# Transposes of unscaled streams in every tile, one square root less in the opening, warming matmuls and an earlier table load

## The chip, the cores and the metric

One core of a Trainium2 chip runs the whole program in one launch. The metric is the device time of that program in microseconds (us). Three runs of the kernel before gave 932.78, 935.88 and 938.04 us, median 935.88.

## The reference, cut to what matters

Input `x` is 2 x 1024 tokens of 512 features. Two blocks follow each other; each is wrapped in a norm before, a norm after and a residual.

```python
x = x + layernorm(attn(layernorm(x)))        # attn: rmsnorm, Mamba-2 scan, rmsnorm, gated MLP (1792 hidden)
x = x + layernorm(ffn(layernorm(x)))         # x between the two is called x1 below

def ffn(x):                                  # 4 streams of 128 features
    x_norm = x * rsqrt(mean(x * x) + 1.19e-7)
    H_res  = sinkhorn_log(x_norm @ W_res.T + base)      # 4x4 per token, 50 iterations
    H_pre, H_post = softmax(x_norm @ W_pre.T + ..), softmax(x_norm @ W_post.T + ..)
    y = (streams weighted by H_pre) @ W_branch
    return H_res mixed streams + y spread by H_post
```

## The kernel before, in words

The 2048 tokens are cut into 8 tiles of 256 tokens (`NA` = 8, `TA` = 256), each tile into 2 blocks of 128 (`CA` = 2). The program has two phases, each a block of five instruction streams, one per engine, ordered by hand with semaphores.

**Phase one** does the first norm, the projection into the scan, the scan, and the output projection, tile by tile, with the MLP's first gate products at its end. Its opening is: VectorE takes the statistics of tile 0 (`ln_stats`, `ln_moments`, lines 724 to 735). GpSimd turns them into two scales per token (`ln_scales`, L396): `rstd`, the root of the first norm, and `rr`, the root of the first norm and of the RMS norm behind it in one; it is a chain of seven instructions, each waiting for the one before, two of them the power -0.5. VectorE scales the tile (`rms_out`, L746), TensorE transposes it (`u_transpose`, L1052), ScalarE rounds it (`u_high`, L496), VectorE forms the remainder (`u_low`, L755), and TensorE projects it (`in_proj`, L1065) in five pairs of 24 matmuls. The weights are rounded on ScalarE (`win_high`) and their remainders formed on VectorE (`win_low`) in between. After that a `dt` chain on VectorE (`dt_chain`, L793) waits for a small transpose on TensorE (`dt_transpose`, L1100) that stands behind the third pair.

**Phase two** runs the MLP in 112 beats (8 tiles of 14 slices of 128 hidden features; `begins(w)`, L1412, is the planned start of beat w, 4.4 us apart after the first 13). In a beat TensorE does the down product of the slice before, the gate product of the next slice and its up product; VectorE multiplies gate and up, ScalarE rounds. The second block's work is laid into the gaps by a planner: Python generators in VectorE's stream (`advance`, L2044) keep a planned clock `now[0]`, put each step's VectorE instructions out in the order of that clock, and enter due times (`due[kind, b]`) from which the streams of TensorE, ScalarE, GpSimd and the DMA queue pick their instructions in order. `LAST` is the planned end of the beats. `tensor_slot` and `scalar_slot` (L1468, L1471) round a due time up to a place in the beat. Of the planner's three lists, `chains` (the Sinkhorn loops and softmaxes, one small instruction at a time) go before `front` and `wide`, except that the last tile's front goes first of all; a chain may issue again 0.235 us after its last instruction, and an instruction counts 0.112 us.

For each tile m the second block goes: `mlp_out` and `x1_sum` (x1, its statistics), `x1_scales` on GpSimd (L2187: eight instructions, roots `xr` for the norm and `xbx` for norm and RMS norm together), `streams` (L1692: VectorE scales x1 in place), transposes of the scaled streams on TensorE (`stream_transpose`, L2476, waits for `xn_ready`), a copy on ScalarE (`tr_copy`), logits on TensorE (`stream_logits`), `logits` and `mixer_inputs` on VectorE, three exponentials on ScalarE (`exps`, L2327), then `sinkhorn` (L1819: 50 iterations of six dependent instructions on VectorE) and `softmax`, `x_pre`, and the mixing of the two blocks with their norms (`mix_stats`, `mix_norm`, `final`). A Sinkhorn loop lasts longer than a tile, so two or three loops are under way at once. They are called u5, u6 and u7 below, after their tile.

The last tile already has another order (`last_front`, L1585): its transposes read x1 as it is (`b in LATE`), `xq` for its logit scale is one VectorE instruction, GpSimd's part is `last_x1_scales` (L2219), and its streams are scaled either before the logits or, put on `wide`, after them (L1674). `WARM` (L1410) is the planned spacing of its logits.

Of the kernel before, what the change touches and what calls it, by code (L numbers as in the profile page):

```python
# [25 lines left out]
P = 128  # L26
# [69 lines left out]
def mamba_mlp_mhc(nc, x, w_in, w_dt, conv_w, conv_b, w_out, gate_w, up_w, down_w, ln_w,  # L96
# [9 lines left out]
    with ExitStack() as whole:  # L106
# [69 lines left out]
        with ExitStack() as st:  # L176
# [131 lines left out]
            with nc.Block() as block:  # L308
# [54 lines left out]
                def _(pool):  # L363
# [32 lines left out]
                    def ln_scales(m):  # L396

                        s = Steps(pool, scales, 7)
# [314 lines left out]
                def _(dve):  # L713
# [23 lines left out]
                    def ln_out(m, q):  # L737

                        if not (isinstance(m, int) and m <= 1):
                            dve.wait_ge(h_ready, (m - 1) * CA)  # L740
                        dve.wait_ge(scales, m * 7 + 7)
                        for t in range(CA):
                            v.tensor_scalar(h0[:, q, t, :], x_t[:, q, t, :], mom[:, t, 0:1], rstd[:, t:t + 1],
                                            ALU.subtract, ALU.mult).then_inc(h0_ready, 1)

                    def rms_out(m, q):  # L746

                        dve.wait_ge(scales, m * 7 + 7)
# [300 lines left out]
                def _(pe):  # L1049
# [136 lines left out]

                    pe.wait_ge(su_g, SU_G)
# [58 lines left out]
        with ExitStack() as st:  # L1246
# [18 lines left out]
            shiftc = sb(st, "shiftc", [P, 1])  # L1265
            NBLK = TOK // P
# [143 lines left out]
            WARM = (1.75,)  # L1410
# [60 lines left out]
            def scalar_slot(t):  # L1471
                if t > LAST:
                    return t
# [6 lines left out]
            with nc.Block() as block:  # L1480

                @block.vector
                def _(dve):
# [75 lines left out]
                    def x1_sum(m):  # L1559
# [4 lines left out]
                        for t in range(CA):  # L1564
# [3 lines left out]
                            yield 0.59  # L1568
                        due["load h", m + 1] = now[0]
                        if m > 0:  # L1570
                            dve.wait_ge(mom_x, m * CA)
# [6 lines left out]
                        v.memset(idles[:, 1:2], 0.0)  # L1578
                        for t in range(CA):
# [3 lines left out]
                        yield 0.25  # L1583

                    def last_front():  # L1585
# [29 lines left out]
                        def x1_stats(t):  # L1615
                            b = first + t
                            dve.wait_ge(mom_x, m * CA)
# [29 lines left out]
                        dve.wait_ge(mom_x, NBLK)  # L1647
                        v.tensor_scalar(xq[:, first:first + CA], xm[:, first:first + CA, 1], 1.0 + EPS_MHC, EPS_MHC * EPS,
                                        ALU.mult, ALU.add).then_inc(mom_x, 1)
                        due["last x1 scales", m] = now[0] + 0.1  # L1650
# [23 lines left out]
                        scaled = due["last x1 scales", m] + 2.0  # L1674
# [10 lines left out]
                    def bank_session(t, kind, b):  # L1685
                        at = tensor_slot(max(t, bank[0]))
                        copies[kind, b] = bank[1]
                        bank[1] += 1
                        due[kind, b] = at
                        return at  # L1690

                    def streams(m):  # L1692
                        dve.wait_ge(lnx, m * 8 + 2)
                        for t in range(CA):
                            b = m * CA + t
                            v.tensor_scalar(xs[:, b % XS, :], xs[:, b % XS, :], xm[:, b, 0:1], xr[:, b:b + 1],
                                            ALU.subtract, ALU.mult).then_inc(xn_ready, 1)
                            if m < NA - 1:
                                at = bank_session(now[0] + 1.3, "transpose", b)
                                due["transpose copy", b] = scalar_slot(max(at + 0.5, due.get(("logits", b - 1), 0) + 0.5))  # L1700
                                bank[0] = due["transpose copy", b] + 1.2
                                due["logits", b] = tensor_slot(bank[0])
                            else:
                                if b < NBLK - 1:
                                    bank_session(now[0] + 0.5, "transpose", b)
                                else:
                                    copies["transpose", b] = bank[1]
                                    bank[1] += 1
                                    due["transpose", b] = now[0] + 0.5
                                due["transpose copy", b] = due["transpose", b] + 1.2  # L1710
                                due["logits", b] = due["transpose copy", b] + 0.7
                                bank[0] = due["logits", b]
                            yield 0.485
                        chains.append([due["logits", b] + (2.2 if m == NA - 1 else LOGITS), logits(m), (0.235, 0.1)])
# [302 lines left out]
                    def final(b):  # L2017
# [16 lines left out]
                        dve.wait_ge(lnx, b // CA * 8 + 7)  # L2034
# [140 lines left out]
                def _(pool):  # L2175
# [11 lines left out]
                    def x1_scales(m):  # L2187
# [408 lines left out]
```

## Time and profile before

| | us |
|---|---|
| runs, median (lowest to highest) | 935.88 (932.78 to 938.04) |
| the profiled execution's own time | 935.89 |
| its span in the trace | 933.8 |
| TensorE, VectorE busy | 791.4, 783.4 |
| ScalarE, GpSimd busy | 432.1, 171.4 |
| granted TensorE clock, mean (share of 2.4 GHz) | 0.937 |

The span is the profiled execution from its first to its last instruction. 2.1 us lie around it in that execution's time. Busy shares are averages over stages with different limits, so the stages are read one by one in the rows below.

### The profile page before, as it was taken

The numbers are of one execution on the slowest core, as the hardware profiler recorded it, in microseconds if no ns is written. First come the engines' busy times: TensorE is split into PE (matmuls) and PEld (weight loads), VectorE is DVE, ScalarE is ACT, GpSimd is POOL, SyncE is SP. The second block draws the span as 40 slices with busy tenths as digits, with TensorE's granted clock in tenths as the row PEclk, the third lists the DMA queues.
The fourth block names the chain that finished last, engine by engine and source line by source line (L and its number), as shares of the span: only waits on it lengthen the run. The fifth ranks groups of instructions, "written<-read, shape, count | busy, mean of one in ns | idle before, by whom it ended". The sixth has DMA issues, their size and how long they took to land. (4 is left out here: it accounts for less than half of the span.)

```text
span 933.8 us, 18064 instructions
## 1 busy us (share of the span) xinstructions
PE 791.4 (85%) x5416; PEld 710.2 (76%) x5416; DVE 783.4 (84%) x3804; ACT 432.1 (46%) x1120; POOL 171.4 (18%) x318
## 2 busy tenths in 40 slices
PE   4799999999997898999999999999999999961000
PEld 4688788788785787899999899989998999950000
DVE  6898988888887346648899899889899898989998
ACT  5546556556557344232142631461552643733263
POOL 2223223123112000100100300111113113231232
PEclk9999999999999799999999999999999999975555
DMA  9101011011006055532312232223454353521342
GB/s 337 48 24 69 1 68 67 0 67 45 10 36 248 23 166 152 164 124 68 103 57 67 94 104 89 81 68 115 108 125 152 92 126 113 114 58 40 73 78 69
DMA packets 39908, 85.05 MB, mean 91 GB/s; under 512 B 4752, under 2 KB 7440, under 8 KB 39312
## 3 DMA queue, kind: packets, MB, share of 16 engines
q1 hardware_dynamic: 34064, 73.58, 24.2%
q0 software_dynamic: 5760, 10.49, 6.7%
q8 instruction: 36, 0.59, 0.2%
q14 instruction: 48, 0.39, 0.1%
HBM read 57.31 MB, written 16.25 MB: 79 GB/s over the span
## 5 line engine op out<-in xcount | busy, mean ns | idle before, releaser
L170 PE MATMUL bank<-h_hi,up_hi 128*128 128x256 f32 x448 | 129.7, 290 | 3.0 <-DVE up_lo L1488 3.0
L170 PE MATMUL bank<-h_hi,gate_hi 128*128 128x256 f32 x448 | 128.1, 286 | 0.7 <-PEq L308 0.7
L170 PE MATMUL bank<-h_lo,up_hi 128*128 128x256 f32 x448 | 126.7, 283 | 0.0
L170 PE MATMUL bank<-h_hi,up_lo 128*128 128x256 f32 x448 | 126.6, 283 | 0.0
L170 PE MATMUL bank<-h_hi,gate_lo 128*128 128x256 f32 x448 | 126.1, 281 | 0.0
L170 PE MATMUL bank<-h_lo,gate_hi 128*128 128x256 f32 x448 | 125.4, 280 | 0.0
L2313 ACT CAST g_hi<-th 128x256 fp32r<-128x256 f32 x100 | 40.5, 405 | 156.0 <-DVE th L1527 153.6
L1082 PE MATMUL bank<-u_hi,win_hi 128*128 128x256 f32 x320 | 99.0, 309 | 3.1 <-DVE u_lo L758 1.4
L2469 PE MATMUL bank<-dn_hi,g_hi 128*128 128x512 f32 x224 | 90.0, 402 | 3.6 <-DVE g_lo L1535 2.6
L1082 PE MATMUL bank<-u_lo,win_hi 128*128 128x256 f32 x320 | 91.6, 286 | 0.0
L1082 PE MATMUL bank<-u_hi,win_lo 128*128 128x256 f32 x320 | 91.6, 286 | 0.0
L170 PEld LDWEIGHTS bank<-h_hi,up_hi 128*128 128x128 f32 x448 | 85.4, 191 | 6.4 <-DVE up_lo L1488 6.1
L170 PEld LDWEIGHTS bank<-h_hi,gate_hi 128*128 128x128 f32 x448 | 85.2, 190 | 5.6 <-ACT th_early L610 0.9
L170 PEld LDWEIGHTS bank<-h_hi,gate_lo 128*128 128x128 f32 x448 | 85.0, 190 | 4.9 <-issue 0.8
L2469 PE MATMUL bank<-dn_lo,g_hi 128*128 128x512 f32 x224 | 88.4, 395 | 0.0
L2469 PE MATMUL bank<-dn_hi,g_lo 128*128 128x512 f32 x224 | 87.9, 392 | 0.0
L2306 ACT ACTIVATE th<-bank 128x256 f32<-128x256 f32 x100 | 38.4, 384 | 105.9 <-PE bank L170 105.7
L170 PEld LDWEIGHTS bank<-h_lo,up_hi 128*128 128x128 f32 x448 | 85.6, 191 | 0.0
L170 PEld LDWEIGHTS bank<-h_hi,up_lo 128*128 128x128 f32 x448 | 85.4, 191 | 0.1
L170 PEld LDWEIGHTS bank<-h_lo,gate_hi 128*128 128x128 f32 x448 | 84.9, 190 | 0.0
L1852 DVE TENSOR_REDUCE colv<-pm 128x8 f32<-128x32 f32 x400 | 74.6, 203 | 1.9
L2374 ACT ACTIVATE prod<-xs,pm 128x128 f32<-128x128 f32 x200 | 63.4, 390 | 25.3 <-DVE pm L1862 18.9
(260 smaller groups left out, 2133.7 us busy)
## 6 DMA issues: line engine op xcount, KB each, us to landing
dn_lo<-down_lo_scr SPq DMA_DIRECT2D x98, 256.0 KB, 2.6
mix<-prod POOLq DMA_DIRECT2D x32, 256.0 KB, 3.4
x_t<-in_x SPq DMA_DIRECT2D x8, 512.0 KB, 4.4
h_scr<-h SPq DMA_DIRECT2D x8, 512.0 KB, 2.6
h2t_scr<-h2t SPq DMA_DIRECT2D x8, 512.0 KB, 2.9
h_first<-h2t_scr SPq DMA_DIRECT2D x8, 512.0 KB, 4.0
hm<-h_scr SPq DMA_DIRECT2D x8, 512.0 KB, 4.1
xs<-in_x SPq DMA_DIRECT2D x8, 512.0 KB, 4.7
```

The source lines that it names most:

```text
L170: ins = t_.matmul(out, wv[:, j, k * P:k * P + P], hv[:, m % 2, k, :], start=(n == 0), stop=(n == 3 * KD - 1))
L1082: ins = t_.matmul(bank[:, c * TA:c * TA + TA], wv[:, k, col:col + P], uv[:, k, :], start=(n == 0), stop=(n == 3 * KD - 1))
L1852: s.done(v.tensor_reduce(col_v(u), by_col(p4), AX.X, ALU.add))
L2306: a.activation(th_of(i), b_gate[i % 2][:, 0:TA], ACT.Silu).then_inc(th_ready, 1)
L2313: a.copy(g_hi[:, q, :], th_of(i)).then_inc(gh_ready, 1)
L2374: ins = a.activation(prod_of(b, n)[:, ii * P:ii * P + P], xs[:, b % XS, n * P:n * P + P], ACT.Copy, scale=block_mixer(b, ii, n))
L2469: ins = t_.matmul(b_down[t][:, :], gv[:, q, t * P:t * P + P], wv, start=(j == 0 and n == 0), stop=(j == NJ - 1 and n == 2))
```

## The change

Four edits:

1. In the opening, `ln_scales` finds `rr` as the power -0.5 of (variance + eps) x eps + variance, which needs no `rstd`; `rstd` comes behind it. Five instructions instead of seven, and `rms_out` waits for the fourth only.
2. TensorE issues 34 transposes of the identity as soon as the identity is made, ahead of its first wait for the whole setup.
3. In phase two every tile takes the last tile's order: the transposes wait for `x1_ready` and read x1; `xq` is made on VectorE; the scaling of the streams (`streams`) comes behind and waits for the transposes (`xt_done`); the planner enters transposes, copies and logits while x1 is made. `last_x1_scales` becomes the only `x1_scales`.
4. At the end: 30 matmuls of no use behind the last down product on TensorE; one exponential of a single column on ScalarE in the last beat, so that its table is loaded there; ScalarE's planned work that would fall between `LAST` + 1.0 and `LAST` + 7.5 is moved to `LAST` + 7.5 (`QUIET`); the logits' planned spacing `WARM` goes from 1.75 to 0.95.

```diff
@@ ln_scales (GpSimd, phase one)
                         s.done(g.tensor_tensor(ve[:, :], mom[:, :, 1], epsc[:, 0:CA], ALU.add))
                         s.wait()
-                        s.done(g.tensor_tensor(rstd[:, :], ve[:, :], halfc[:, 0:CA], ALU.pow))
+                        s.done(g.tensor_tensor(qv[:, :], ve[:, :], epsc[:, 0:CA], ALU.mult))
                         s.wait()
-                        s.done(g.tensor_tensor(qv[:, :], rstd[:, :], rstd[:, :], ALU.mult))
-                        s.wait()
-                        s.done(g.tensor_tensor(qv[:, :], qv[:, :], mom[:, :, 1], ALU.mult))
-                        s.wait()
-                        s.done(g.tensor_tensor(qv[:, :], qv[:, :], epsc[:, 0:CA], ALU.add))
+                        s.done(g.tensor_tensor(qv[:, :], qv[:, :], mom[:, :, 1], ALU.add))
                         s.wait()
                         s.done(g.tensor_tensor(rr[:, :], qv[:, :], halfc[:, 0:CA], ALU.pow))
-                        s.wait()
-                        s.done(g.tensor_tensor(rr[:, :], rr[:, :], rstd[:, :], ALU.mult))
+                        s.done(g.tensor_tensor(rstd[:, :], ve[:, :], halfc[:, 0:CA], ALU.pow))
@@ rms_out
-                        dve.wait_ge(scales, m * 7 + 7)
+                        dve.wait_ge(scales, m * 5 + 4)
@@ TensorE, phase one
+                    pe.wait_ge(su_g, 3)
+                    for _ in range(34):
+                        t_.transpose(b_y[:, 0:P], ident[:, :], ident[:, :])
                     pe.wait_ge(su_g, SU_G)
                     u_transpose(0)
@@ planner
-            WARM = (1.75,)
+            QUIET = 7.5
+            WARM = (0.95,)
             def scalar_slot(t):
+                if LAST + 1.0 < t < LAST + QUIET:
+                    return LAST + QUIET
@@ x1_sum (VectorE)
                                                    ALU.mult, ALU.add).then_inc(x1_ready, 1)
                             yield 0.59
+                            at = bank_session(now[0] + 0.9, "transpose", b)
+                            due["transpose copy", b] = scalar_slot(max(at + 0.5, due.get(("logits", b - 1), 0) + 0.5))
+                            bank[0] = due["transpose copy", b] + 1.2
+                            due["logits", b] = tensor_slot(bank[0])
...
-                        due["x1 scales", m] = now[0] + 0.3
-                        front.append([now[0] + 1.9, streams(m), m])
                         yield 0.25
+                        dve.wait_ge(mom_x, m * (CA + 1) + CA)
+                        v.tensor_scalar(xq[:, pair], xm[:, pair, 1], 1.0 + EPS_MHC, EPS_MHC * EPS, ALU.mult, ALU.add)\
+                            .then_inc(mom_x, 1)
+                        due["x1 scales", m] = now[0] + 0.2
+                        chains.append([max(due["logits", m * CA + CA - 1] + LOGITS, now[0] + 2.0), logits(m), (0.235, 0.1)])
+                        front.append([now[0] + 3.0, streams(m), m])
+                        yield 0.1
+                    def streams(m):
+                        dve.wait_ge(lnx, m * 8 + 3)
+                        for t in range(CA):
+                            b = m * CA + t
+                            while due["transpose", b] + 1.2 > now[0]:
+                                yield None
+                            dve.wait_ge(xt_done, b + 1)
+                            v.tensor_scalar(xs[:, b % XS, :], xs[:, b % XS, :], xm[:, b, 0:1], xr[:, b:b + 1],
+                                            ALU.subtract, ALU.mult).then_inc(xn_ready, 1)
+                            yield 0.485
@@ logits (VectorE)
-                        dve.wait_ge(lnx, m * 8 + (6 if m < NA - 1 else 1))
+                        dve.wait_ge(lnx, m * 8 + 1)
@@ x1_scales (GpSimd): the old one of eight instructions goes; last_x1_scales takes its name and its place
+                        pool.wait_ge(mom_x, m * (CA + 1) + CA + 1)
                         s.done(g.tensor_tensor(xbx[:, pair], xq[:, pair], halfc[:, :], ALU.pow))
                         s.done(g.tensor_tensor(xv[:, pair], xm[:, pair, 1], epsc[:, :], ALU.add))
                         s.wait()
                         s.done(g.tensor_tensor(xr[:, pair], xv[:, pair], halfc[:, :], ALU.pow))
@@ ScalarE, phase two
+                        if w == NI - 1:
+                            a.activation(exp_out[:, :], shiftc[:, :], ACT.Exp)
@@ stream_transpose (TensorE)
-                        if b in LATE:
-                            pe.wait_ge(x1_ready, b + 1)
-                        else:
-                            pe.wait_ge(xn_ready, b + 1)
+                        pe.wait_ge(x1_ready, b + 1)
@@ TensorE, end of phase two
                     down(NI - 1)
+                    for _ in range(30):
+                        t_.matmul(b_gate[0][:, 0:TA], up_hi[:, 0, 0:P], g_hi[:, 0, :], start=True, stop=True)
                     streams_work(LAST + 0.1, 1e9)
```

## Rows read from the trace of the kernel before

**Rows 1.** Windows: stage; busy us (count) of PE, PEld, DVE, ACT, POOL; PEclk; DMA share; GB/s

```profile
740.00:826.40 86.40, 86.22 (x614) 80.55 (x613) 82.26 (x548) 42.65 (x126) 21.24 (x37) 1.00 0.51 119
```

**Rows 2.** Timeline of the opening: start, length, engine, line, operation, [idle before, releaser]

```profile
6.61 0.19 POOL L403 TENSOR_TENSOR ve<-mom,epsc 128x2 f32<-128x2 f32 x1 [1.70 <-DVE mom L735]
6.88 0.70 POOL L405 TENSOR_TENSOR rstd<-ve,halfc 128x2 f32<-128x2 f32 x1
...
6.98 3.30 ACT L482 ACTIVATE win_hi<-win_raw,ln_sb 128x256 fp32r<-128x256 f32 x8 [4.66 <-DMA win_raw<-in_w_in]
...
8.48 0.71 POOL L413 TENSOR_TENSOR rr<-qv,halfc 128x2 f32<-128x2 f32 x1
...
9.50 1.00 DVE L752 TENSOR_SCALAR u<-x_t,mom,rr 128x512 f32<-128x512 f32 x2 [2.98 <-POOL rr L415]
...
10.65 1.94 PE L1061 MATMUL bank<-ident,u 128*128 128x128 f32 x8 [10.65 <-DVE u L752]
...
11.78 0.59 ACT L501 CAST u_hi<-bank 128x512 fp32r<-128x512 f32 x1 [1.50 <-PE bank L1061]
...
13.25 0.69 DVE L758 TENSOR_TENSOR u_lo<-bank,u_hi 128x512 fp32r<-128x512 f32 x1 [0.16 <-ACT u_hi L501]
...
27.17 0.17 DVE L799 TENSOR_TENSOR pre<-bank,rows_sb 128x8 f32<-128x8 f32 x1 [0.96 <-PE bank L1103]
...
49.28 0.23 POOL L403 TENSOR_TENSOR ve<-mom,epsc 128x2 f32<-128x2 f32 x1 [7.69 <-DVE mom L735]
```

**Rows 3.** Windows of TensorE alone: stage, PE busy (count), PEclk, DMA share, GB/s

```profile
17.00:19.80 2.80, 2.80 (x15) 1.00 1.11 478
19.80:23.00 3.20, 3.20 (x28) 1.00 1.00 430
...
829.00:829.50 0.50, 0.00 (x0) 0.50 0.00 0
```

**Rows 4.** Timeline of TensorE: last down matmul, last tile's transposes and second logits

```profile
826.44 0.40 PE L2469 MATMUL bank<-dn_hi,g_lo 128*128 128x512 f32 x1
...
830.61 2.34 PE L2486 MATMUL bank<-ident,xs 128*128 128x128 f32 x8 [3.77 <-DVE xs L1612]
...
834.31 1.88 PE L2496 MATMUL bank<-wlog,up_raw 128*128 128x24 f32 x8
```

**Rows 5.** Timeline of VectorE, ScalarE and GpSimd from u7's logits on

```profile
833.29 0.17 DVE L1648 TENSOR_SCALAR xq<-xm 128x2 f32<-128x2 f32 x1
...
833.54 0.71 POOL L2224 TENSOR_TENSOR xbx<-xq,halfc 128x2 f32<-128x2 f32 x1 [2.30 <-DVE xq L1648]
...
835.21 1.00 DVE L1670 TENSOR_SCALAR xs<-xs,xm,xr 128x512 f32<-128x512 f32 x2
...
836.64 0.39 DVE L1729 SCALAR_TENSOR_TENSOR lg<-bank,xbx,rows_sb 128x24 f32<-128x24 f32 x2
...
837.29 0.19 DVE L1757 TENSOR_TENSOR zl<-lg,rowv 128x32 f32<-128x32 f32 x1
...
837.47 0.81 ACT L2389 ACTIVATE mix<-mix,fs,fr 128x512 f32<-128x512 f32 x1 [3.90 <-POOL fs L2245]
...
838.30 1.28 ACT L2329 ACT_TABLE_LOAD   x1
...
839.86 0.18 DVE L1826 TENSOR_REDUCE rowv<-ze 128x8 f32<-128x32 f32 x1 [1.70 <-ACT ze L2329]
...
850.99 2.44 ACT L2374 ACTIVATE prod<-xs,pm 128x128 f32<-128x128 f32 x8 [9.69 <-DVE pm L1862]
```

**Rows 6.** Chain of waits, Sinkhorn column sums: start, length, engine, line (x2: two loops)

```profile
842.38 0.23 DVE colv L1852 x2
...
844.09 0.23 DVE colv L1852 x2
...
862.97 0.24 DVE colv L1852 x2
...
864.35 0.24 DVE colv L1852 x2
```

More of the change, by code:

```diff
@@ L396, in ln_scales @@
                     def ln_scales(m):
-                        s = Steps(pool, scales, 7)
+                        s = Steps(pool, scales, 5)
                         s.begin(m)
@@ L740, in ln_out @@
                             dve.wait_ge(h_ready, (m - 1) * CA)
-                        dve.wait_ge(scales, m * 7 + 7)
+                        dve.wait_ge(scales, m * 5 + 5)
                         for t in range(CA):
@@ L1578, in x1_sum, with bank_session @@
                         v.memset(idles[:, 1:2], 0.0)
+                        pair = slice(m * CA, m * CA + CA)
                         for t in range(CA):
                             v.bn_aggr(xm[:, m * CA + t, :], x6[:, t, :]).then_inc(mom_x, 1)
[L1581 to L1582 removed]
                         yield 0.25
+                        dve.wait_ge(mom_x, m * (CA + 1) + CA)
[5 more added lines that the diff above has]
+                        yield 0.1
+                    def bank_session(t, kind, b):
+                        at = tensor_slot(max(t, bank[0]))
+                        copies[kind, b] = bank[1]
+                        bank[1] += 1
+                        due[kind, b] = at
+                        return at
+                    def streams(m):
[8 more added lines that the diff above has]
+                            yield 0.485
                     def last_front():
@@ L1646, in last_front @@
                         yield 0.2
-                        dve.wait_ge(mom_x, NBLK)
+                        dve.wait_ge(mom_x, m * (CA + 1) + CA)
                         v.tensor_scalar(xq[:, first:first + CA], xm[:, first:first + CA, 1], 1.0 + EPS_MHC, EPS_MHC * EPS,
                                         ALU.mult, ALU.add).then_inc(mom_x, 1)
-                        due["last x1 scales", m] = now[0] + 0.1
+                        due["x1 scales", m] = now[0] + 0.1
                         for t in range(CA):
@@ L1672, in streams_now @@
                                 yield 0.45
-                        scaled = due["last x1 scales", m] + 2.0
+                        scaled = due["x1 scales", m] + 2.0
                         if scaled + 0.8 < done:
@@ L1683, in last_front @@
                         yield from logits(m)
[L1685 to L1702, printed above, removed]
-                            else:
[L1704 to L1714, printed above, removed]
                     def logits(m):
                         u = UNIT[m]
-                        dve.wait_ge(lnx, m * 8 + (6 if m < NA - 1 else 1))
+                        dve.wait_ge(lnx, m * 8 + 1)
                         if m < NA - 1:
@@ L2264, in pair_add @@
                         pool.dma_start(mix_of(b), prod_of(b, n), accum_op=ALU.add).then_inc(moved, 16)
-                    for _, (kind, *n) in planned(("out scale", "x1 scales", "last out scale", "last x1 scales", "mix scale", "add", "pair add"), -1, 1e9):
+                    for _, (kind, *n) in planned(("out scale", "x1 scales", "last out scale", "mix scale", "add", "pair add"), -1, 1e9):
                         if kind == "pair add":
@@ L2272, in _ @@
                             last_out_scale(*n)
-                        if kind == "last x1 scales":
-                            last_x1_scales(*n)
                         if kind == "out scale":
```

34 lines of the change are left out of this document (6 added, 28 removed).

## The prediction

> **What bounds the kernel now.** I read the stages first, then the two places where TensorE is not the bound: the opening and the end. In the beats of phase two TensorE is busy 86.22 of 86.40 us at the full clock [rows 1]: the reader is to see that nothing moved there can pay unless it takes TensorE's work away, and the change takes none (the same transposes and logits are issued). VectorE is busy 82.26 us of the same stretch, so it has 4.1 us to spare in 86, about 0.2 in each beat of 4.5.
>
> In the opening the chain is GpSimd's roots, VectorE's `u`, TensorE's transposes, ScalarE's rounding, VectorE's remainder [rows 2]. `u` waits 2.98 us for GpSimd; from the end of the second `u_lo` (13.25 + 0.69 = 13.94) VectorE runs on without a gap until it waits 0.96 us for TensorE at 27.17. TensorE is slow there: from 17.0 to 19.8 it starts 15 matmuls in 2.80 us (0.187 each), from 19.8 to 23.0 it starts 28 in 3.20 (0.114 each) [rows 3]. The granted-clock column says 1.00 in both, but the spacing says that the full rate (2.4 GHz) came only near 19.9; the reader is to trust the spacing. It came after TensorE had worked without a gap from about 14.
>
> The end is a chain again. After the last down matmul (826.44 + 0.40 = 826.84) TensorE idles 3.77 us [rows 4]; in that gap its granted clock falls, and stands at 0.50 (1.2 GHz) from 829.0 on [rows 3]. VectorE then makes u7's logits at 836.64, ScalarE is first held by a mix norm (0.81 us) and a table load (1.28 us), and VectorE waits 1.70 us for the first exponential and starts u7's loop at 839.86 [rows 5]. From there 50 iterations run one after the other; they are paced by the loops under way: with three loops an iteration takes 844.09 - 842.38 = 1.71 us, with two 864.35 - 862.97 = 1.38 us [rows 6]. Everything behind them hangs on u7's end, so u7's start and what is pushed between its steps are what count.
>
> **The opening, part by part.** GpSimd: the old chain is `ve` at 6.61, the first power at 6.88, three small ones, the second power at 8.48, one more product, then `u` at 9.50 [rows 2]. A small step is 0.27 us from start to start (6.61 to 6.88). The new chain is three small steps and one power: the power starts at 6.61 + 3 x 0.27 = 7.42 and takes 0.71, so `u` starts at about 8.17, which is 1.33 us earlier. `rstd` follows with its own power; it is wanted only by `ln_out`, much later. In all later tiles GpSimd waits for VectorE before this chain (7.69 us at 49.28 [rows 2]), so two instructions less are worth nothing there.
>
> The 34 transposes: eight of them take 1.94 us now [rows 2], 0.24 each with the last one's tail, so 34 take at most 8.2 us, from the identity at about 1.7 to 9.9; less if the clock comes up on the way. `u` is ready at 8.17 + 1.00 = 9.17. At the slowest the real transposes start 0.7 us late; if the rate doubles on the way, they start on time. VectorE's and ScalarE's work does not wait for these 34.
>
> Behind that ScalarE decides: its first eight weight roundings end at 6.98 + 3.30 = 10.28 [rows 2], after the first four transposes. Then one rounding (0.59) and two remainders (0.69 each) give 10.28 + 0.59 + 0.07 + 1.38 = 12.3 for the second `u_lo`, against 13.94: 1.65 us earlier. VectorE carries that through to the wait at 27.17. That wait goes too if TensorE gains more than VectorE: with the full rate from the start, the 5.9 us of slow matmuls (14.0 to 19.9) shrink to 5.9 x 0.114 / 0.2 = 3.4, so TensorE stands 1.65 + 2.5 us earlier and VectorE finds its operand there. The opening then gives 1.65 + 0.96 = 2.6 us. With the slow rate kept it gives 1.65, with 34 late transposes as well 1.0. I take 2.6: TensorE would have worked almost without a gap since 1.7, and in the rows the rate doubled after unbroken work from 14. Behind 27 us nothing runs by a clock of its own (weights and x tiles are long loaded), so the gain reaches the end of phase one.
>
> A page speaks against that. In the trace no stretch holds transposes alone for long, so the rows cannot show whether they bring the full rate. The Trainium skill, "TensorE: Matmul & The Clock Gate", section "Part 4: PE-mode transpose", says that the full clock does not come on with transposes; by it the opening would give 1.65 us and the sum below would be 0.96 less.
>
> **The beats.** Each of seven tiles gets one more VectorE instruction (0.17 us, as `xq` in [rows 5]), three fewer on GpSimd, and its transposes about 4.1 us earlier in the plan: before, they follow statistics (1.43), scales (1.65), and 1.3 of margin after x1; now 0.9 after the first x1's end. TensorE's queue now waits for x1 instead of the scaled streams, with the next products queued behind; VectorE's streams wait for the transposes, with the gate-up product queued behind. Cover: 0.2 us per beat of VectorE, and margins of the plan. I take 0; bounds: a gain of 0.9 (TensorE's idle 0.18 us of 86.4 [rows 1] over seven tiles of 61.6 us) and a loss of 1.2 (7 x 0.17 with no cover).
>
> **The end.** Thirty matmuls at the full rate take 30 x 0.114 = 3.4 us [rows 3], from 826.84 to 830.3; the transposes want TensorE at 830.61 [rows 4]. They fit, and the clock need not fall. But the clock is worth little by itself: what sets the logits on VectorE is the plan. With t the planned issue of the second x1, `xq` ends at t + 2.2 and the old logits stand at t + 5.55 (the second logits at t + 3.6, plus 1.75 and 0.2); the trace has 836.64 - 833.29 = 3.35 us between the two [rows 5], just as planned. With `WARM` 0.95 they stand at t + 3.95, so 1.60 us earlier, at 835.04. GpSimd's `xbx` is there (833.54 + 0.71 [rows 5]), and TensorE at the full clock has the second logits ready; at half clock they end at 834.31 + 1.88 = 836.19 [rows 4], and the gain is 0.45.
>
> The table load and the mix norm: with the load done in the last beat, where ScalarE is idle, and the norm moved to `LAST` + 7.5, behind the exponentials, the exponential starts when `zl` is there, and VectorE's wait of 1.70 us goes [rows 5]. u7's loop starts 1.60 + 1.70 = 3.3 us earlier, at 836.56. What is late next is u7's own chain.
>
> Given back: the scaling of the last streams (1.00 us at 835.21 [rows 5]) stood ahead of the logits; the plan now puts it behind them, because its time t + 5.0 is past t + 3.95. It lands between u7's steps while two loops fill VectorE, and costs 1.0. Won besides: u5 starts 4.1 us earlier in its tile, which at 2.6 iterations a beat (4.4 less 0.67 of the MLP's own, by 6 x 0.235) is 2.4 iterations fewer with three loops under way; u5 now ends at about 850.99 [rows 5]. Each saves 1.71 - 1.38 = 0.33 [rows 6]: 0.8. The end gives 3.3 - 1.0 + 0.8 = 3.1 us, from 1.0 (half clock, and u5 no sooner: 0.45 + 1.7 - 1.0) to 4 (the streams hidden in a wait).
>
> In the trace the load ends at 838.30 + 1.28 = 839.58 and VectorE already reads the first exponential at 839.86, so 1.28 us is the whole price [rows 5]. The Trainium skill, "ScalarE: Activation LUTs", section "What ACT_TABLE_LOAD costs", adds a drain of about 1.38 us; by it the end would give 1.4 more. The row decides.
>
> **The sum.** 2.6 + 0 + 3.1 = 5.7 us. The profiled execution took 935.89 us, a hundredth from the median, so 935.9 - 5.7 = **930.2 us**. A measurement tells about 0.5% (4.7 us, below 931.2) from no change.
>
> **Rivals.**
> - The 34 transposes do not bring the full rate: the opening gives 1.65, and the time is 931.2. For it: the rule above, and the gap of about 2 us that remains between transposes and projection, much like the gap at the end in which the clock fell. Against: TensorE is active from 1.7 on.
> - The end gives most back: logits at half clock, u5 no sooner, 1.15 us in place of 3.1; with the full opening 932.1. For it: VectorE is busy nearly all of the time there, so every piece moved costs its length. Against: the warm matmuls just fill the gap.
> - More at the end: the mixes of u4 leave u7's stretch as the pipeline runs earlier, and the streams find a gap: about 2 us more, 928.2.
> - Slower: VectorE's streams wait for transposes that come one place (a third of a beat, 1.47 us) late. The plan leaves 1.2 us, four transposes take about half of that, so 0.7 is cover; 1.47 late costs 0.8 on each of 14 blocks, 11 us, and the gate-up product behind passes it to TensorE: 941.2. It decides from 1.1 us of lateness on (0.4 x 14 = 5.7). Against it: the old logits waited on TensorE by the same kind of margin, and TensorE is busy 99.8% [rows 1].
>
> **How the numbers follow.** Forecast 0.50, no full rate 0.17, end given back 0.14, more 0.13, slower 0.06. Faster by over 0.5%: four fifths of the first, half of the second, two fifths of the third, all of the fourth: 0.67; slower by over 0.5%: half of the last, 0.03; the rest, 0.30, within. Low end: the fourth case with a microsecond of scatter, 927; high end: an opening of 1.0 and an end of 1.0, 934. Only the slower case is left out, and the tails.
>
> **What would show it.** Right: `u` at about 8.2; matmuls 0.114 apart from the first; no wait at the first `pre`; in the beats the same busy share of TensorE; granted clock 1.00 through the last transposes; no table load near u7's exponentials; u7's loop 10 us after the last down matmul instead of 13.0; 1.0 us of streams inside it. Wrong: slow matmuls in the opening, TensorE waiting for x1 or VectorE for transposes in the beats, or ScalarE with other work ahead of the exponentials.

## The result and the profile after

Twenty runs of the changed kernel, beside twenty of the kernel before on the same chips, have a median of 930.68 us (927.75 to 936.07) against 935.32 (932.67 to 939.53): a ratio of 0.9961, 95% interval 0.9948 to 0.9973, or 3.6 us less (2.5 to 4.9). The forecast was 930.2 with 5.7 us less. The time came within half a microsecond; the gain did not, and by the bound of 0.5% the result lies in "same" (given 0.30), not in "faster" (0.67). The profiled execution took 932.7 us, with a span of 931.0. One of the twelve runs of e2 below took 4464.94 us, in a slow state, and is left out of its median and ratio.

**The opening.** Timeline of the changed kernel (start, length, engine, line, operation, [idle before, releaser]), answering to [rows 2]:

```profile
1.77 6.69 PE L1184 MATMUL bank<-ident 128*128 128x128 f32 x34 [1.77 <-POOL ident L375]
...
7.66 3.30 ACT L477 ACTIVATE win_hi<-win_raw,ln_sb 128x256 fp32r<-128x256 f32 x8 [5.33 <-DMA win_raw<-in_w_in]
...
7.90 0.71 POOL L409 TENSOR_TENSOR rr<-qv,halfc 128x2 f32<-128x2 f32 x1
...
8.64 1.00 DVE L747 TENSOR_SCALAR u<-x_t,mom,rr 128x512 f32<-128x512 f32 x2 [1.64 <-POOL rr L409]
...
9.79 1.06 PE L1056 MATMUL bank<-ident,u 128*128 128x128 f32 x8 [1.33 <-DVE u L747]
...
11.46 1.29 DVE L753 TENSOR_TENSOR u_lo<-bank,u_hi 128x512 fp32r<-128x512 f32 x2 [0.23 <-ACT u_hi L496]
...
12.80 0.39 PE L1077 MATMUL bank<-u_hi,win_hi 128*128 128x256 f32 x1 [1.95 <-DVE u_lo L753]
```

`u` waits 1.64 us for GpSimd, 1.34 less than before, as forecast. (It starts only 0.86 us earlier here, as the statistics of the tile start at 5.42 us instead of 4.95, when x has landed.) Eight transposes of `u` take 1.06 us, not 1.94: the full rate is there. The windows of TensorE alone (stage, busy and count, PEclk, DMA share, GB/s), answering to [rows 3], show that it does not stay:

```profile
2.00:7.00 5.00, 5.00 (x25) 1.00 0.88 268
7.50:8.40 0.90, 0.90 (x9) 1.00 0.60 121
12.80:14.28 1.48, 1.48 (x12) 1.00 1.09 383
14.30:17.70 3.40, 3.40 (x18) 0.50 1.07 441
17.80:23.00 5.20, 5.20 (x46) 1.00 0.99 425
```

The identity's transposes start 0.20 us apart and end 0.10 apart: transposes alone raised the rate. (As before, the column reads 1.00 in the slow part ahead of the first rise.) Then TensorE idles 1.33 and 1.95 us around `u`'s transposes, and the clock stands at 0.50 (1.2 of 2.4 GHz) from 14.3 to 17.7, under the first products.

**The beats.** Windows of all engines (stage; busy and count of PE, PEld, DVE, ACT, POOL; PEclk; DMA share; GB/s) from the 14th to the last gate-up product, first of the kernel before, then of the changed one:

```profile
382.52:823.82 441.30, 438.47 (x3147) 410.93 (x3146) 389.32 (x2330) 180.35 (x494) 65.29 (x136) 1.00 0.38 104
```

```profile
382.14:824.33 442.19, 439.16 (x3145) 410.61 (x3144) 394.23 (x2382) 181.16 (x494) 56.07 (x116) 1.00 0.38 104
```

VectorE has 4.9 us more in almost the same stretch, which is 0.9 us longer. TensorE's idle time in it is 2.83 us before and 3.03 now.

**The end.** Timeline of the changed kernel from the last down matmul on, answering to [rows 4, 5]:

```profile
825.17 1.28 ACT L2412 ACT_TABLE_LOAD   x1
826.46 0.20 ACT L2412 ACTIVATE exp_out<-shiftc 128x1 f32<-128x1 f32 x1
...
826.95 0.39 PE L2447 MATMUL bank<-dn_hi,g_lo 128*128 128x512 f32 x1
827.17 3.76 PE L2522 MATMUL bank<-g_hi,up_hi 128*128 128x256 f32 x30
...
834.08 1.07 PE L2471 MATMUL bank<-wlog,up_raw 128*128 128x24 f32 x8
...
834.21 0.17 DVE L1678 TENSOR_SCALAR xq<-xm 128x2 f32<-128x2 f32 x1
...
834.51 0.70 DVE L2035 SCALAR_TENSOR_TENSOR mix<-xs,xri,mix 128x512 f32<-128x512 f32 x1
...
836.16 0.39 DVE L1728 SCALAR_TENSOR_TENSOR lg<-bank,xbx,rows_sb 128x24 f32<-128x24 f32 x2
...
837.58 0.18 DVE L1825 TENSOR_REDUCE rowv<-ze 128x8 f32<-128x32 f32 x1
...
845.33 0.54 DVE L1700 TENSOR_SCALAR xs<-xs,xm,xr 128x512 f32<-128x512 f32 x1
845.97 0.50 DVE L1700 TENSOR_SCALAR xs<-xs,xm,xr 128x512 f32<-128x512 f32 x1
```

The loop starts 10.63 us behind the start of the last down matmul, against 839.86 - 826.44 = 13.42 [rows 4, 5]: 2.8 of the 3.3 forecast. Most of the rest is that `xq` comes 7.26 us behind that start instead of 6.85. The matmuls hold the clock (second logits 1.07 us, not 1.88), no load stands near the exponentials, and the streams' 1.0 us lies in the loop. But a mix piece (834.51) has taken their place ahead of the logits.

Not foreseen is the stretch behind the last loop. VectorE and ScalarE there, first before, then changed:

```profile
917.08 2.44 ACT L2374 ACTIVATE prod<-xs,pm 128x128 f32<-128x128 f32 x8 [9.19 <-DVE pm L1862]
...
918.39 0.69 DVE L1909 BATCH_NORM_STATS2 f<-up_raw 128x6 f32<-128x512 f32 x1
...
919.72 0.69 DVE L1909 BATCH_NORM_STATS2 f<-up_raw 128x6 f32<-128x512 f32 x1
```

```profile
910.58 0.68 DVE L1908 BATCH_NORM_STATS2 f<-up_raw 128x6 f32<-128x512 f32 x1
...
911.73 0.68 DVE L1908 BATCH_NORM_STATS2 f<-up_raw 128x6 f32<-128x512 f32 x1
...
917.05 2.44 ACT L2350 ACTIVATE prod<-xs,pm 128x128 f32<-128x128 f32 x8 [1.52 <-DVE pm L1861]
```

The loop itself ends at the same time in both (917.05, 917.08), though it started 2.3 us earlier; but the norms of u6's two blocks, which stood behind it, are now done inside it, and the stretch behind is 14.4 instead of 17.2 us.

### The profile page after: what moved, and what is told of

Its sections match the earlier page's. It is cut to its first block, busy times and chain, and to the rows that moved or that the text cites. A ratio compares the mean times of both kernels' runs of the same rounds, so it can differ in the third digit from the quotient of the medians.

```text
span 931.0 us, 18165 instructions
## 1 busy us (share of the span) xinstructions
PE 798.3 (86%) x5480; PEld 716.2 (77%) x5480; DVE 785.3 (84%) x3811; ACT 432.8 (46%) x1121; POOL 157.5 (17%) x281
## 4 chain that ended last, share of the span: by engine, by line
PE 41%; DVE 11%; DMA 6%; ACT 3%; issue 2%; POOL 1%; DVEq 0%; SPq 0%; POOLq 0%; ACTq 0%
PE bank L170 26%; PE bank L2447 13%; DMA mix<-prod 3%; DMA dn_raw<-in_down_w 2%; DVE colv L1851 1%; DVE colv L1854 1%; DVE pm L1857 1%; DVE rowv L1844 1%; DVE pm L1847 1%; PE bank L2471 1%; DVE rowv L1841 1%; DMA down_lo_scr<-dn_lo 1%; ACT prod L2350 1%; PE bank L2461 1%; DVE ybr L1890 0%
## 5 line engine op out<-in xcount | busy, mean ns | idle before, releaser
L1854 DVE RECIPROCAL colv<-colv 128x8 f32<-128x8 f32 x400 | 74.4, 197 | 1.9
```

The lines of the kernel that those rows point to most:

```text
L1854: s.done(v.reciprocal(col, col))
```

## The experiments

Each ratio is against runs of the kernel before on the same chip. From each profiled execution: "lead", how much earlier VectorE's instructions come than in the kernel before at 45 to 80 us; "seam", mean granted clock from 300 to 330 us, the end of phase one; "beats", from the 14th to the 112th gate-up product; then from the last down matmul's start to the first row sum of the last loop ("head"), to the loop's last scaling ("loop"), and to the end ("behind"). These columns are of one execution each, which need not be a typical one: those of e1 and e3 were the fastest of their runs (929.75, 930.58), those of e8 and e9 the slowest (927.34, 927.06).

| kernel | median (range where used), us | ratio [95%] | lead | seam | beats | head | loop | behind |
|---|---|---|---|---|---|---|---|---|
| before | 935.32 (932.67 to 939.53) | 1 | 0 | 0.83 | 441.3 | 13.4 | 76.7 | 17.2 |
| changed | 930.68 (927.75 to 936.07) | 0.9961 [0.9948, 0.9973] | 2.2 | 0.83 | 442.2 | 10.6 | 79.0 | 14.4 |
| e1 opening alone | 932.5 | 0.9981 [0.9966, 0.9996] | 1.7 | 0.94 | 440.5 | 13.4 | 76.8 | 17.2 |
| e2 no opening | 933.29 | 0.9994 [0.9981, 1.0008] | 0.1 | 0.83 | 442.6 | 11.3 | 79.0 | 14.4 |
| e3 end alone | 933.11 | 0.9993 [0.9979, 1.0006] | 0.0 | 0.94 | 440.7 | 10.1 | 78.3 | 17.2 |
| e4 order alone | 933.85 | 0.9990 [0.9977, 1.0003] | -0.1 | 0.83 | 442.4 | 12.6 | 78.0 | 14.4 |
| e5 no transposes | 932.04 | 0.9972 [0.9957, 0.9986] | 0.5 | 0.83 | 442.7 | 11.0 | 79.0 | 14.4 |
| e6 no matmuls | 932.04 | 0.9972 [0.9957, 0.9987] | 1.6 | 0.89 | 442.6 | 11.4 | 79.0 | 14.4 |
| e7 no exponential | 930.48 | 0.9957 [0.9939, 0.9975] | 0.3 | 0.94 | 441.8 | 10.8 | 79.0 | 14.4 |
| e8 filled | 926.03 (925.27 to 927.34) | 0.9907 [0.9888, 0.9925] | 3.8 | 1.00 | 442.4 | 11.4 | 79.0 | 14.4 |
| e9 filled, old order | 925.55 (924.38 to 927.06) | 0.9908 [0.9892, 0.9925] | 2.8 | 1.00 | 440.8 | 10.1 | 78.2 | 17.2 |
| e10 filler alone | 928.24 (927.43 to 930.4) | 0.9942 [0.9925, 0.9959] | 1.4 | 1.00 | 441.0 | 13.4 | 76.8 | 17.2 |
| e11 filled, later branch | 928.51 (927.17 to 929.18) | 0.9943 [0.9927, 0.9958] | 3.1 | 1.00 | 445.1 | 11.2 | 79.0 | 14.4 |
| e12 seam filled | 925.42 (924.47 to 926.1) | 0.9912 [0.9896, 0.9928] | 1.9 | 1.00 | 441.3 | 10.4 | 79.0 | 14.4 |

### e1 to e4: the change in parts

e1 is the kernel before with edits 1 (all of `ln_scales`) and 2:

```diff
-                        dve.wait_ge(scales, m * 7 + 7)
+                        dve.wait_ge(scales, m * 5 + 4)
...
+                    pe.wait_ge(su_g, 3)
+                    for _ in range(34):
+                        t_.transpose(b_y[:, 0:P], ident[:, :], ident[:, :])
```

> The kernel before with the opening's two edits alone (shorter root chain, 34 transposes). Theory 1, the opening's 2.2 us are carried to the end: 2 to 2.7 us faster than before, and in the trace the first beat, the last down matmul and the end all 1.6 to 2.7 us earlier. Theory 2, the first 14 beats, which wait for weight loads, take the opening's gain back whatever starts earlier: the time as before within 0.7 us, the first beat 1.6 us or more earlier, the beat 13 and the last down matmul within 0.7 us of before.

e2 is the changed kernel without edits 1 and 2 (the same lines taken out).

> The changed kernel without the opening's two edits. Theory 1 (opening carried, end worth about 3): 2.5 to 3.5 us faster than before, so 2 to 2.7 us slower than the changed kernel. Theory 2 (opening taken back in the first beats): as fast as the changed kernel, 3.6 us faster than before. By both the u7 loop starts about 10.2 us after the last down matmul instead of 13.0.

e3 is the kernel before with edit 4:

```diff
-            WARM = (1.75,)
+            WARM = (0.95,)
+            QUIET = 7.5
+                            a.activation(exp_out[:, :], shiftc[:, :], ACT.Exp)
+                    for _ in range(30):
+                        t_.matmul(b_gate[0][:, 0:TA], up_hi[:, 0, 0:P], g_hi[:, 0, :], start=True, stop=True)
```

> The kernel before with the four edits at the end alone (30 matmuls, early table load, the held-back ScalarE work, closer logits); the tiles' order is the old one. Theory 1, the end's gain is the earlier start of the u7 loop and the new order of the tiles adds only u5's earlier end: u7 starts about 3 us earlier after the last down matmul, the time is 1 to 2.5 us below before. Rival, what paid at the end is that the mixes of blocks 12 and 13 are done before the u7 loop ends, and that comes with the tiles' new order: u7 starts 3 us earlier but the stretch behind its end stays 17 us, and the time is within 1 us of before.

e4 is the kernel before with edit 3 (x1 read by the transposes, streams behind them):

```diff
-                            pe.wait_ge(xn_ready, b + 1)
+                        pe.wait_ge(x1_ready, b + 1)
```

> The kernel before with the tiles' new order alone (transposes read x1, streams behind them), old end. Theory 1: the beats neither gain nor lose; u5 ends some 4 us earlier, worth about 0.8, and the time is 0 to 1.5 us below before. Rival (the mixes of blocks 12 and 13 come forward because all units run about a beat earlier): the stretch behind the end of u7 is about 14 us instead of 17, and the time is 2 to 4 us below before. A third: VectorE's wait for the transposes costs beats, and the last down matmul comes 1 us or more later than before.

The opening gives 1.8 us (0.19%), and the rest 0.6 (e2), whose interval holds zero; both theories on e2 had 2.5 us or more for it. By stages the parts are plain. From the last down matmul to the end, the sum of the last three columns, the kernel before takes 107.3 us; e3 105.6, so the end alone gives 1.7, and its head is 3.3 us shorter, just the 1.60 + 1.70 forecast; e4 105.0, so the order alone gives 2.3; both together, in e2, 104.7. They overlap by 1.4, and e4's timeline shows where:

```profile
834.90 1.28 ACT L2303 ACT_TABLE_LOAD   x1
...
838.79 0.19 DVE L1754 TENSOR_TENSOR zl<-lg,rowv 128x32 f32<-128x32 f32 x1
...
839.02 0.23 ACT L2303 ACTIVATE ze<-zl 128x32 f32<-128x32 f32 x1 [2.83 <-DVE zl L1754]
```

In the new order no mix norm is in ScalarE's way, the load runs while ScalarE is idle, and the exponential starts when `zl` is there. The wait of 1.70 us goes without the early exponential.

The table shows also what the order costs and e2's theories left out: 442.4 and 442.6 us for the beats (e4, e2) against 440.5 to 441.3 in the old order.

### e5 to e7: the small parts

e5 takes the 34 transposes out of the changed kernel, with their wait; e6 the 30 matmuls; e7 this:

```diff
-                        if w == NI - 1:
-                            a.activation(exp_out[:, :], shiftc[:, :], ACT.Exp)
```

> The changed kernel without the 34 transposes of the identity; the shorter chain of scales stays. Theory: in the changed kernel these transposes raise TensorE's rate (the matmul spacing fell from 0.213 to 0.109 us inside them). Without them the eight transposes of `u` take about 1.9 us instead of 1.06 and the first products run 0.2 us apart until the clock rises near 18 to 20 us; VectorE keeps the shorter chain (1.4) but finds the wait at the first `pre` again, about 1.0 instead of 0.6, and the projection starts later: from 60 us on the kernel stands 1.2 to 1.5 us ahead of the kernel before, against 2.2 to 2.7 for the changed kernel. Rival: the rate that they bring is lost again before the projection (the clock fell for 3.4 us there), so they are worth under 0.3 us and the lead at 60 us stays at 2.2 or more.

> The changed kernel without the 30 matmuls behind the last down product. Theory (the prediction's condition): the clock falls in the gap, so the last logits on TensorE run 0.21 us apart instead of 0.11 and end about 1.5 to 2 us later; VectorE's logits at 9.2 us behind the last down matmul's start then wait for them, and the loop of the last tile starts 0.6 to 1.0 us later than in the changed kernel (10.6 us behind it), with the end later by as much. Rival: VectorE's logits are held by the plan, by x1 or by a mix piece anyway, and the loop starts within 0.2 us of 10.6.

> The changed kernel without the one exponential in the last beat; the move of ScalarE's planned work and the spacing of the logits stay. Theory from the run of the new order alone, where the table came at 7.96 us behind the last down matmul with ScalarE idle: the load lies in ScalarE's idle time behind the last copy (about 7.1 to 8.4 us), before `zl` is there at about 9.9, and nothing else changes: loop start within 0.2 us of 10.6, end the same. So two parts of the change remove the same wait. Rival (the prediction's): the load stands in front of the exponential and the loop starts 1.3 us later.

e5: TensorE's windows and, from the timeline, the first `pre`:

```profile
14.00:19.40 5.40, 5.40 (x27) 1.00 1.10 447
```

```profile
10.00 1.94 PE L1056 MATMUL bank<-ident,u 128*128 128x128 f32 x8 [10.00 <-DVE u L747]
...
26.71 0.17 DVE L794 TENSOR_TENSOR pre<-bank,rows_sb 128x8 f32<-128x8 f32 x1 [0.96 <-PE bank L1098]
```

e6: VectorE's second logits wait for TensorE:

```profile
835.62 0.24 DVE L1728 SCALAR_TENSOR_TENSOR lg<-bank,xbx,rows_sb 128x24 f32<-128x24 f32 x1 [0.74 <-PE bank L2471]
```

e7: the load in ScalarE's idle time, as in e4, 3.0 us ahead of the exponential:

```profile
831.12 1.28 ACT L2305 ACT_TABLE_LOAD   x1
...
834.11 0.23 ACT L2305 ACTIVATE ze<-zl 128x32 f32<-128x32 f32 x1 [1.70 <-DVE zl L1756]
```

Without the transposes the products stay 0.20 us apart to 19.4, VectorE waits 0.96 us at `pre`, and the lead is 0.5; but this execution's weights landed late (`win_hi` starts at 8.37, not 7.66), so not all of the 1.7 belongs to the transposes. (e7, with the transposes and weights that land later still, has `pre` at 26.02, 0.7 us ahead of e5.) Without the matmuls the head is 11.4 where the changed kernel has 10.6; `xq` came 7.24 us behind the last down matmul's start in e6 and 7.26 in the changed kernel, so this 0.8 is theirs. Without the exponential the loop starts within 0.2 us, and the time is the changed kernel's. e7's lead of only 0.3 has two reasons: its first `win_hi` starts at 8.73, and the rounding of `u` stands behind the eight of them on ScalarE, so that `pre` comes only 1.2 us earlier; and a low clock from 34.2 to 41.0 us takes another 0.9. The landing of the first weights (`win_hi` starts at 6.46 to 8.73 in these executions) may be the opening's next bound. It also moves what the trace gives the opening: in e3, which has the old opening, `win_hi` starts at 6.50, the wait at `pre` is gone too, and `pre` starts at 26.22 instead of 27.17.

### e8, e10, e12: the clock at the seam

The scatter of 8 us was left over. In the kernel before the granted clock stands at 0.50 from 303.3 to 310.1 and from 323.8 to 327.2 us, behind waits of TensorE for `h` of 3.4 and 2.5 us; in e3, the same code up to there, from 304.5 to 307.9 alone. From 295 to 332 us e3 gains 2.8 us on the kernel before, with no cause in its edit. e8 is the changed kernel with transposes of the identity in TensorE's waits:

```diff
-                    for _ in range(34):
+                    for _ in range(44):
                         t_.transpose(b_y[:, 0:P], ident[:, :], ident[:, :])
...
                     u_transpose(0)
+                    for _ in range(15):
+                        t_.transpose(b_y[:, 0:P], ident[:, :], ident[:, :])
...
+                    for _ in range(30):
+                        t_.transpose(b_y[:, 0:P], ident[:, :], ident[:, :])
                     body(0, 0, False, True)
...
                     out_proj(m, 0)
+                    pe.wait_ge(h2t_ready, m * 2)
+                    for _ in range(26):
+                        t_.transpose(b_tp[0][:, 0:P], ident[:, :], ident[:, :])
                     scan_out(m, 1)
...
                     early_gates(6, 8)
+                    for _ in range(18):
+                        t_.transpose(b_tp[0][:, 0:P], ident[:, :], ident[:, :])
                     h2_transpose(m)
```

> The changed kernel with more transposes of the identity where TensorE waits in phase one: 44 instead of 34 at the start, 15 behind the transposes of `u`, 30 ahead of the first scan, 26 ahead of the last scan's output, 18 ahead of the last transposes of h. Theory: the granted clock falls for 3.4 to 10.2 us in all near 302 to 327 us, from execution to execution, because of the waits of 3.4 and 2.5 us there, and for 3.4 us at 12 to 18 and 33 to 42 us; each half-rate stretch of 3.4 us costs about 1.3 us. Filled, the clock stays at 1.00 from the opening to the tail: 1.5 to 4.5 us less at the first beat (the first gate-up product near 331 to 332 us instead of 335.4), a median of 927 to 929 us, and a narrower spread than 8 us. Rival: the filler delays the work behind it, or the clock falls all the same; then the time is the changed kernel's, 930.7, or more.

e10 puts the same transposes into the kernel before, without any of the change; e12 puts the last two groups (26, 18) alone into the changed kernel.

> The kernel before with the filler transposes alone (44 ahead of the first wait, 15, 30, 26 and 18), without the shorter chain of scales, the new order and the parts at the end. Theory: it keeps the granted clock at 1.00 from about 6 us to the tail and so takes away the 3.4 to 10.2 us at half clock near 302 to 327 us and the one near 37; 3 to 6 us less than before, 929.5 to 932, with a spread of 2 to 3 us. Rival: the filler needs the earlier start of the changed opening, and alone gives under 2 us.

> The changed kernel with only the 26 and 18 transposes at the end of phase one (near 300 and 320 us), without the further ones in the opening. Theory: this stretch is where the clock falls by 3.4 to 10.2 us in all, from one execution to the next, so it alone takes most of the spread: 927 to 928.5 us median, spread 2 to 4 us; the opening's filler is worth about 1 to 2 us more. Rival: the opening's half-rate stretches hold most of it, and this gives under 1 us against the changed kernel's 930.7.

TensorE at the seam (stage, busy and count, PEclk, DMA share, GB/s) in the kernel before, in e3 and in e12:

```profile
300.00:330.00 30.00, 23.39 (x134) 0.83 0.09 36
```

```profile
300.00:330.00 30.00, 23.39 (x157) 0.94 0.16 56
```

```profile
300.00:330.00 30.00, 28.20 (x217) 1.00 0.27 87
```

The two groups at the seam are worth all of it: e12 lies at 0.9912 against the changed kernel's 0.9961, 4.6 us, and the range of its five runs is 1.6 us wide, against 8.3 of the changed kernel's twenty. Between 295 and 332 us e12 gains 4.5 us on the kernel before, which had 10.2 us at the low clock. The same stretch gives 2.4 to 2.9 us in the executions with 3.4 us at the low clock (e1, e3, e7), 0.9 in e6 with 6.8, and -0.6 to 0.1 in those with 10.2 (changed, e2, e4, e5). In the kernel before, the transposes alone (e10) give 5.4 us, more than the whole change; and e9 below, on the same chip, lies 2.7 us under e10 (928.24 - 925.55), which is what edits 1 and 4 are worth once the scatter is gone. The further transposes in the opening are not: e8's lead at 60 us is 1.8 more than e12's, yet its time is not lower (926.03, 925.42). In e8 the first 14 beats take 47.1 us, in e12 44.4, and ScalarE's waits for down weights from DMA there are 9.2 and 6.6 us; in these two executions the lead is lost again while weights still arrive. It is not so in every execution: in e11, with the same transposes, the first 14 beats take 44.8 us and these waits 7.1.

### e9 and e11: what the new order is worth

e9 is e8's filler, edits 1, 2 and 4, and the old order. e11 is e8 with one number of the plan:

```diff
-   at = bank_session(now[0] + (0.4 if m == NA - 1 else 1.2), "branch transpose", b)
+   at = bank_session(now[0] + (0.4 if m == NA - 1 else 2.2), "branch transpose", b)
```

> The kernel before with the change's opening, its four parts at the end, and all the filler transposes, but the old order of phase two. With the filler the clock does not fall at other places from one execution to the next, so a microsecond can be told apart. Theory: the new order costs 1.5 to 2 us of TensorE's time in the beats and gains about as much behind the last down product beyond what the parts at the end gain by themselves (a stretch behind the last loop shorter by 2.8, a loop longer by 1.3 for the mix pieces in it, and the wait for the exponential, which both remove): the median lies within 1 us of the filled kernel with the new order, 926.0. Rival: the new order has a net worth as the change means it to have: this kernel is 2 us or more slower, 928 or above.

> The changed kernel with the filler and one number of the plan changed: the transposes of the weighted streams (`ybr`) stand 2.2 instead of 1.2 behind their last VectorE step in the plan. Theory: in the new order TensorE waits 1.6 to 1.7 us for `ybr` at three places in the beats, as VectorE runs behind the plan there; with later places these waits go, the beats 13 to 111 take 441.0 to 441.6 instead of 442.4 us, and the median is 0.8 to 1.4 us lower, near 925. Rival: what follows from them (branch, y, the mixes) moves later as well and costs as much at the end, or another wait takes their place; no change within 0.5 us or slower.

With the seam's scatter gone the two orders lie at 925.55 (old) and 926.03 (new), ratios of 0.9908 and 0.9907 with intervals of about 1.6 us to either side: a net worth of the order by itself, if there is one, is smaller than about 2.3 us, the two intervals taken together. By stages it wins 105.5 - 104.8 = 0.7 us behind the last down matmul and loses 442.4 - 440.8 = 1.6 in the beats. Where it loses: waits of TensorE in the beats (line, what it waited for: us, times, longest), first before, then changed:

```profile
PE bank L2469 <- issue: 1.0, 1, 1.0
PE bank L2511 <- DVE ybr L1891: 0.9, 1, 0.9
PE bank L2496 <- ACT tr L2321: 0.8, 2, 0.6
```

```profile
PE bank L2486 <- DVE ybr L1890: 1.7, 3, 0.8
PE bank L2447 <- issue: 0.5, 1, 0.5
PE bank L2486 <- ACT ybr L2319: 0.3, 1, 0.3
PE bank L2490 <- ACT xpt L2315: 0.3, 1, 0.3
```

The transposes of the weighted streams come due before a fuller VectorE has them. Against that the logits no longer wait for their copy (`tr`), so the sums of these waits are nearly the same. The loss shows when starts are counted: beyond the usual spacing of each kind of matmul, TensorE's steps to these transposes and to the branch products behind them take 4.2 us in the mean of the eight new-order executions and 1.3 in the five of the old order, and the steps to the logits none instead of 1.4. This estimate from the traces' start times leaves 1.5 us, about what the beats lose. e11 put the transposes later, and the theory fell: the waits for VectorE go, but at one tile's end this comes (timeline of e11):

```profile
698.23 0.68 DVE L1553 TENSOR_TENSOR hm<-bank,hm 128x512 f32<-128x512 f32 x1
...
699.01 0.68 DVE L1553 TENSOR_TENSOR hm<-bank,hm 128x512 f32<-128x512 f32 x1
...
699.80 0.47 PE L2456 MATMUL bank<-dn_hi,g_hi 128*128 128x512 f32 x1 [3.34 <-issue]
```

The plan now puts VectorE's reading of the last down product 4.6 us behind that product (1.7 in e8), and the next tile's down product waits for the bank: 3.3 us, with the clock at 0.50 for 3.4 us behind it. The profile calls this "issue"; the matmul starts 0.11 us after the second `hm` ends.

## Why the prediction came out as it did

- **`u` 1.33 earlier: right** in the wait (1.64, not 2.98). **The rate by transposes alone: right**, and the rival's mechanism falls: 0.20 to 0.10 us apart inside the 34. The Trainium skill, "TensorE: Matmul & The Clock Gate", section "Part 4: PE-mode transpose", says that the full clock does not engage for transposes; here it did, in every execution that has them ahead of `u`, so the measurement decides.
- **The opening's 2.6: two steps failed.** One is that the rate stays, "the full rate from the start": the clock fell again under the first products (14.3 to 17.7) in four of the five executions with this opening, in or behind the gap that the rival had named (1.7 to 3.1 us there). In e6, with a gap of 1.6 us, it did not. This cost little, as the wait at `pre` went all the same: `pre` starts 2.2, 2.5, 2.8, 1.2 and 2.8 us earlier than before (changed, e1, e6, e7, e12). The other is "behind 27 us nothing runs by a clock of its own": TensorE waits 3.9 to 4.5 us there, until 34 to 37, and the low clock that comes with it lasts 3.4 us in the kernel before and in the changed one, but 6.8 in e1, e6, e7 and e12, whose lead shrinks by 0.9 to 1.1 (e1's from 2.5 to 1.7). What is left at 60 us is 2.2, 1.7, 1.6, 0.3 and 1.9 us, and 1.8 by e1's times, nearer to the rival's 1.65 than to 2.6. ScalarE's weights, besides, start when they land, not at 6.98.
- **The beats: "I take 0" was wrong, and its bound too.** I priced VectorE's extra 0.17 us and found cover; what costs is that the weighted streams and the branch products behind them are late for TensorE: 1.4 us (442.3 in the mean of the eight new-order executions without e11, 440.9 in that of the five old-order ones, one execution of each kernel), against a bound of 1.2. That the lateness comes from the order of VectorE's pieces is argued; e11 shows only that later places take these waits away. The rival "slower" did not come: VectorE waits for a transpose of the streams once, 2.1 us in the first tile, and TensorE never for x1.
- **The end's 3.1: right in the sum, not in its terms.** From the last down matmul on 107.3 became 104.0: 3.3 less. The head gave 2.8 (3.3 in the old order, e3). The loop gave back 2.3, not 0.2: besides the streams' 1.0 it now has six mix statistics more (12, not 6) and one last product more. And these are gone behind the loop, 2.8, a term that I did not have, having taken the stretch behind it as fixed. u5 does end sooner, 6.4 us behind the loop's start instead of 11.1. The rival "more at the end" had the mixes leave the loop; they entered it.
- **The early exponential** gained nothing in this kernel: the new order removes the same wait. I added 1.70 for it by the old order's timeline. That the load costs just its 1.28 us holds: the exponential starts at 826.46, when it ends. The Trainium skill, "ScalarE: Activation LUTs", section "What ACT_TABLE_LOAD costs", adds a drain of about 1.38 us to a load; this row shows none on either side (ScalarE's work before it ended at 825.16).
- **The time was near by luck.** The terms as measured give 1.8 - 1.4 + 3.3 = 3.7 us, which fits the ratio's 3.6; the forecast had 5.7. The 2 us between (0.8 of the opening by times, 1.4 in the beats) hide in a scatter that I had not looked into: my base of 935.9 lies 0.6 above the median of twenty, and the two medians are 4.6 apart where the ratio has 3.6. The scatter comes from the seam, where neither kernel does anything different.

## What to carry to other kernels

Where runs of one kernel scatter by more than the gain in question, compare two executions stage by stage before pricing an edit: here 4.5 us lay behind two waits in which the clock fell, more than the whole change. Work that must not delay anything can fill such waits: e9, e10 and e12 beat both kernels. When a step is moved in a plan made by hand, price not only its instructions but who finds its operand late at the new place; and when two edits remove one wait, count it once.

## What was not expected of the hardware

- The granted clock falls for different lengths behind the same waits: 10.2 us in all at the seam in the kernel before, 3.4 in e3. In the twenty runs of the changed kernel the four longest (934.49 to 936.07 us) have mean clocks of 0.935 to 0.937, the four shortest (927.75 to 928.64) 0.941 to 0.945.
- Behind the start of the last down matmul the granted clock falls after 2.5 to 5.3 us in the five executions without the thirty matmuls, and after 7.3 to 9.9 in the nine with them. In five of these nine (e2, e3, e5, e8, e11) that is before the second logits are done, and these take 1.35 to 1.90 us instead of 1.07; in e8 they end 9.9 instead of 8.2 us behind that start, still ahead of VectorE's reading of them (10.2).
